# Low edge products and the second bias on 64 rows each of the TensorE array

## The edit

The low edge products (`w_edge_lo`) read only rows 0 to 63, the high part of the edge features. The bias product reads only rows 64 to 127, where `half_share` is 2/64 and `b2_parts` holds the high part in rows 64 to 95 and the low part in rows 96 to 127. The bias product of chunk c - 1 moves from `core` into `edge_inputs(c)`, where its two matmuls alternate with the two low products of z, followed by the gate's two low products. The last chunk's bias stays in `core`. `start` and `stop` are given once a bank instead of once a half bank. The product of the low part of the features with the low part of the weights is no longer made.

```diff
--- before.py
+++ after.py
@@ -104,6 +104,7 @@
             w2_hi = sb(l0, "w2_hi", [P, 2, HID], f32r)
             w2_lo = sb(l0, "w2_lo", [P, 2, HID], f32r)
             b2_parts = sb(l0, "b2_parts", [2 * SHARES, HID], f32r)
+            half_share = sb(l0, "half_share", [2 * SHARES, P], f32r)
             ea_in = sb(l0, "ea_in", [P, SLOTS, CHUNK], f32)
             ea_parts = sb(l0, "ea_parts", [P, SLOTS, CHUNK], f32r)
             relu_hi = sb(l0, "relu_hi", [P, 2, 2 * CHUNK], f32r)
@@ -588,6 +589,7 @@
         def _(act):
             s = nc.scalar
             act.wait_ge(consts, 1)
+            s.mul(half_share[:], ones_c[0:2 * SHARES, 0:P], 2 / SHARES)
             s.mul(share[:], ones_c[0:2 * SHARES, 0:P], 1 / SHARES).then_inc(act_consts, 1)
             act.wait_ge(w_in, 9 * 16)
             s.copy(w_node_hi[:], w_node[:]).then_inc(w_hi_done, 1)
@@ -833,7 +835,8 @@
             dve.wait_ge(w_hi_done, 4)
             v.tensor_tensor(w_node_lo[:], w_node[:], w_node_hi[:], ALU.subtract).then_inc(w_lo_done, 1)
             v.tensor_tensor(w_edge_lo[:], w_edge[:], w_edge_hi[:], ALU.subtract)
-            v.tensor_tensor(b2_parts[SHARES:, :], b2_sb[SHARES:, :], b2_parts[SHARES:, :], ALU.subtract)
+            low = slice(SHARES + SHARES // 2, 2 * SHARES)
+            v.tensor_tensor(b2_parts[low, :], b2_sb[low, :], b2_parts[low, :], ALU.subtract)
             v.tensor_tensor(w2_lo[:], w2_sb[:], w2_hi[:], ALU.subtract).then_inc(w_lo_done, 1)
 
             def row_statistics(rows, w):
@@ -1266,29 +1269,37 @@
 
 
                 pe.wait_ge(ea_lo_done, c + 1)
+                high, low = slice(0, EDGE_DIM), slice(EDGE_DIM, 2 * EDGE_DIM)
                 for m in range(2):
                     to = bank[c % 2][:, m * CHUNK:(m + 1) * CHUNK]
                     for i in range(2):
-                        tr(to[:, i * P:(i + 1) * P], gath[:, slot, i, m * P:(m + 1) * P], i == 0, False)
+                        tr(to[:, i * P:(i + 1) * P], gath[:, slot, i, m * P:(m + 1) * P], m == 0 and i == 0, False)
                     mm(to, w_edge_hi[:, m * P:(m + 1) * P], ea_parts[:, slot, :], False, False)
-                    last = mm(to, w_edge_lo[:, m * P:(m + 1) * P], ea_parts[:, slot, :], False, True)
+                for i in range(2):
+                    mm(bank[2 + c % 2][:, i * HID:(i + 1) * HID], ea_parts[:, slot, i * P:(i + 1) * P], w_edge_hi[:, HID:], i == 0, False)
+                after(pe, msg_done, c - 2)
+                for m in range(2):
+                    last = mm(bank[c % 2][:, m * CHUNK:(m + 1) * CHUNK], w_edge_lo[high, m * P:(m + 1) * P], ea_parts[high, slot, :], False, m == 1)
+                    if c >= 1:
+                        mm(bank[4 + (c - 1) % 2][:, m * HID:(m + 1) * HID], half_share[low, :], b2_parts[low, :], m == 0, False)
                 last.then_inc(z_ready, 1)
                 for i in range(2):
-                    to = bank[2 + c % 2][:, i * HID:(i + 1) * HID]
-                    mm(to, ea_parts[:, slot, i * P:(i + 1) * P], w_edge_hi[:, HID:], True, False)
-                    last = mm(to, ea_parts[:, slot, i * P:(i + 1) * P], w_edge_lo[:, HID:], False, True)
+                    last = mm(bank[2 + c % 2][:, i * HID:(i + 1) * HID], ea_parts[high, slot, i * P:(i + 1) * P], w_edge_lo[high, HID:], False, i == 1)
                 last.then_inc(gate_ready, 1)
 
             def core(n):
                 pe.wait_ge(relu_lo_done, n + 1)
+                if n == CHUNKS - 1:
+                    pe.wait_ge(msg_done, n - 1)
+                    for i in range(2):
+                        mm(bank[4 + n % 2][:, i * HID:(i + 1) * HID], half_share[SHARES:, :], b2_parts[SHARES:, :], i == 0, False)
                 for i in range(2):
                     to = bank[4 + n % 2][:, i * HID:(i + 1) * HID]
-                    mm(to, share[:], b2_parts[:], True, False)
                     for c in range(2):
                         tile = slice(c * CHUNK + i * P, c * CHUNK + (i + 1) * P)
                         mm(to, relu_hi[:, n % 2, tile], w2_hi[:, c, :], False, False)
                         mm(to, relu_hi[:, n % 2, tile], w2_lo[:, c, :], False, False)
-                        last = mm(to, relu_lo[:, n % 2, tile], w2_hi[:, c, :], False, c == 1)
+                        last = mm(to, relu_lo[:, n % 2, tile], w2_hi[:, c, :], False, i == 1 and c == 1)
                 last.then_inc(core_ready, 1)
 
             def sum_messages(b):
```

## The program it belongs to

```python
ei = jnp.concatenate([x[src], edge_attr], axis=-1)      # 256 + 64 features
core = jnp.maximum(ei @ W1 + b1, 0.0) @ W2 + b2
gate = jax.nn.sigmoid(ei @ Wg + bg)
msg = gate * core
agg = jax.ops.segment_sum(msg, dst, num_segments=x.shape[0])
```

## Baseline

| | |
|---|---|
| median of three runs | 1885.41 us (1884.04 to 1888.03) |
| the profiled execution | 1886.16 us, span 1884.4 us |
| PE (matmuls) busy | 1573.4 us, 83% |
| PEld (weight loads) busy | 1409.5 us, 75% |
| DVE (VectorE) busy | 1498.6 us, 80% |
| ACT (ScalarE) busy | 1204.8 us, 64% |
| POOL (GpSimd) busy | 988.4 us, 52% |
| granted TensorE clock, mean | 0.938 |

### Its profile

The page is one execution under the profiler, slowest core; times in us unless marked ns, Lnnn a source line. Parts: engine busy times, 40 slices in busy tenths (PEclk is TensorE's granted clock), DMA queues, the critical chain, the costliest instruction groups (busy, mean ns, idle before and its releaser), DMA issues. The chain is left out here.

```text
span 1884.4 us, 40302 instructions
## 1 busy us (share of the span) xinstructions
PE 1573.4 (83%) x10541; PEld 1409.5 (75%) x10541; DVE 1498.6 (80%) x3330; ACT 1204.8 (64%) x2883; POOL 988.4 (52%) x1072
## 2 busy tenths in 40 slices
PE   6979999999999999993755888788878877878874
PEld 3769999999999999971645766667667666766653
DVE  5559998999899998978754877877877887887866
ACT  1458888888788888853532656565566655656663
POOL 0446555665555655525645455555555555555316
PEclk9989999999999999997887999999998998999977
DMA  4456666666666666620158566666666666666622
GB/s 122 157 172 187 179 182 174 186 184 183 173 178 183 183 180 177 180 70 29 74 224 268 140 185 182 183 184 190 184 186 182 185 176 178 194 182 189 226 95 94
DMA packets 158122, 319.42 MB, mean 170 GB/s; under 512 B 29479, under 2 KB 96776, under 8 KB 157412
## 3 DMA queue, kind: packets, MB, share of 16 engines
q0 software_dynamic: 66560, 219.06, 41.1%
q1 hardware_dynamic: 91364, 98.01, 16.7%
HBM read 291.90 MB, written 25.06 MB: 168 GB/s over the span
## 5 line engine op out<-in xcount | busy, mean ns | idle before, releaser
L477 POOL DMA_INDIRECT gath<-edge_in_tab,idx x392 | 415.5, 1060 | 293.1 <-issue 159.4
L1181 PE MATMUL bank<-weighted,hot 128*128 128x260 f32 x880 | 254.8, 416 | 68.9 <-ACT hot L725 45.8
L490 POOL DMA_INDIRECT kept_more<-kv_tab,idx x176 | 173.2, 984 | 156.2 <-issue 59.4
L1181 PEld LDWEIGHTS bank<-weighted,hot 128*128 128x128 f32 x880 | 161.4, 203 | 97.6 <-ACT hot L725 55.3
L1181 PE MATMUL bank<-w_lo,relu_hi 128*128 128x256 f32 x784 | 222.8, 284 | 0.0
L1181 PE MATMUL bank<-w_hi,relu_lo 128*128 128x256 f32 x784 | 222.5, 284 | 0.0
L1181 PE MATMUL bank<-w_hi,relu_hi 128*128 128x256 f32 x784 | 222.1, 283 | 0.0
L490 POOL DMA_INDIRECT hs<-kv_tab,idx x132 | 133.6, 1012 | 106.6 <-PE bank L1181 49.7
L490 POOL DMA_INDIRECT xs<-kv_tab,idx x132 | 130.2, 986 | 95.9 <-DVE weighted L1089 42.0
L632 ACT ACTIVATE relu_hi<-bank 128x512 fp32r<-128x512 f32 x196 | 117.3, 598 | 95.3 <-PE bank L1181 67.7
L929 DVE TENSOR_TENSOR msg_lo<-msg,msg_hi 128x512 fp32r<-128x512 f32 x196 | 136.2, 695 | 32.3 <-ACT msg_hi L643 26.0
(11 more groups left out here) (270 smaller groups left out, 4992.2 us busy)
## 6 DMA issues: line engine op xcount, KB each, us to landing
block_row<-row_tab SPq DMA_DIRECT2D x440, 64.0 KB
ea_in<-in_ea SPq DMA_DIRECT2D x392, 64.0 KB
kv_tab<-qkv_row SPq DMA_DIRECT2D x26, 258.0 KB, 2.4
edge_in_tab<-node_row SPq DMA_DIRECT2D x26, 256.0 KB, 2.0
gath<-edge_in_tab,idx POOLq DMA_INDIRECT x392
xs<-in_x SPq DMA_DIRECT2D x1, 3328.0 KB, 15.3
rows_tab<-xs SPq DMA_DIRECT2D x1, 3328.0 KB, 11.1
rows_tab<-hs SPq DMA_DIRECT2D x1, 3328.0 KB
```

Source lines behind the costliest of these rows:

```text
L477: g.indirect_dma_start(gath[:, q, i, :], None, edge_in_tab, bass.IndirectOffsetOnAxis(ap=idx[:, half, q, i:i + 1], axis=0)).then_inc(gath_ ...
L490: g.indirect_dma_start(kept(u, 0, KVW)[:, i, :], None, kv_tab, bass.IndirectOffsetOnAxis(ap=idx1[:, half, u % BATCH, i:i + 1], axis=0)).th ...
L1181: return nc.tensor.matmul(out_, lhsT=lhs, rhs=rhs, start=start, stop=stop)
```

## A guess before measuring

TensorE was taken to bound the edge stage at 3.66 us a chunk. Two stops cost 0.38 us, less 0.24 us saved: 0.14 us x196 = 27 us slower, near 1912 us; predicted 1910 us, range 1855 to 1942.

## On the chip

Slower: a run takes 0.75% more time than it did.

The changed kernel takes 1903.29 us (median of 11 runs, 1899.55 to 1914.17); the kernel before, run beside it, 1889.49 us (11 runs, 1882.29 to 1897.21). The ratio is 1.0075, 95% interval 1.0052 to 1.0098: slower by 0.75%, some 14 us. A second measurement on another chip gave 1.0092 (1.0062 to 1.0122).

A forecast was written before the change was run, and what follows sets the result against it.

The forecast's parts named there:

- the pairs run side by side and save 0.24 us: Edge stage: two pairs of 64-row matmuls a chunk overlap, saving 2 x 0.12 = 0.24 us, 47 us over 196 chunks.
- each change stops the stream: TensorE's edge stream: each change between 128 and 64 rows costs 0.12 to 0.24 us, likeliest 0.19; two a chunk, 0.38 us.
- the stream's 0.14 us a chunk goes into the time whole: Edge stage: stops of 0.38 us less 0.24 us saved make each of 196 chunks 0.14 us longer, 27 us slower.
- TensorE's own pace: Edge stage: TensorE, busy 295.35 of 300 us, sets the pace at 3.66 us a chunk; VectorE comes next at 3.31 us.
- the added wait: Wait on msg_done in the edge stage: should be free, as VectorE does that product ahead of the low edges.
- The way to the other side: Edge stage: short stops, weight loads slip in, all 47 us show, 3.42 us a chunk, about 1842 us; faster: chance 0.26.

## Looking back

### Why the prediction had the side right, and which step was off

- **Main cause of the slower time.** The changed kernel goes at the pace of TensorE's stream, and that stream is longer. Going from 128-row to 64-row matmuls and back holds TensorE for 0.19 to 0.20 us each time, twice a chunk: about 0.38 us, against 0.24 us saved by the two pairs. The usual chunk grows from 3.532 to 3.680 us, 29 us in all; of that, 0.133 us a chunk go away when all products are made of 128 rows again in the same order (3.547 us). With four changes a chunk instead of two it was 4.087 us and the kernel 4.1% slower than before. Of the 29 us some 16 come back because TensorE's waits shrink at the same time, and 0.75%, some 14 us, shows.
- **What is not shown: how the 0.75% divides between the row use and the new order.** With all products of 128 rows in the same order the kernel was still 0.45% slower than before (0.19 to 0.71%), as its waits had grown to 0.167 us a chunk. So taking the changes of rows out shortens the stream but doesn't bring the time back. A kernel with the 64-row pairs and z as early as before wasn't run.
- **That the pairs run side by side and save 0.24 us: right.** Both matmuls of a pair start within 0.003 us. With the bias in the same half as the low products, the chunk took 0.240 us more. The Trainium skill, TensorEngine Tiling (Array Packing), Key Properties, says that different tiles "can execute LdWeights and Matmul in parallel"; the trace agrees, with both the loads (401.16 and 401.17 us) and the matmuls (401.17 us both).
- **That each change stops the stream, estimated at 0.19 us: right.** The late starts are 0.21 and 0.22 us going in and 0.21 and 0.22 us going out, instead of 0.12 each: 0.19 us a change. The reading came from the prologue of the kernel before, where 98-row and one-row f32 matmuls alternate and each change costs some 0.27 us. The step from 0.27 down to 0.19 us was not worked out, so that it fits so closely is in part luck. The same section of the skill says that "Changing tiling mode (not just tile) drains the TensorE"; the trace agrees: the first weight load behind a change starts together with its matmul (401.83 us both), while in the stream it runs 0.12 us ahead.
- **The step that failed: that the stream's 0.14 us a chunk goes into the time whole, 27 us.** The stream grew by 0.148 us, 29 us in all, but the kernel only by 14 us. The prediction took 3.66 us a chunk, with TensorE busy for 98%, as TensorE's own pace. The usual chunk was 3.53 us, and 0.13 us in the mean were waits, nearly all of the product with W2 for relu_lo (the low part of relu(z), which VectorE makes), hidden in part because matmul records overlap. With a longer stream in the same order the waits are shorter: 0.167 us a chunk at 3.547 us, 0.046 at 3.680 and 0.023 at 3.920 (the bias in the same half as the low products). Against the kernel before they fell by 0.08 us, which gives back 16 us. So the forecast of 1910 us was some 10 us above 1899.5 us, which is 1.0075 times the first median of 1885.41 us.
- **A term that was left out: the order.** The changed kernel makes the low products of z behind the gate's high ones, so z is complete two products later, and relu_lo has less time before it is wanted. The prediction gave this nothing; of the reordering it priced only the added wait, as free. The bias moved alone, with its wait, is 0.6% faster than before (1882.92 against 1894.21 us). The later z alone is 0.55% slower (1903.45 us); both together, with 128 rows, 0.45% slower. In the changed kernel the longer stream hides most of this: its waits are 0.05 us a chunk, against 0.17 us with 128 rows in the same order. The costs of order and of row use therefore don't add up. That relu_lo is the link shows in the starts: where the first product with W2 comes late, it starts 0.055 us after relu_lo has ended. That the later z makes it late more often is read from four kernels that differ in order; relu_lo itself wasn't made longer or shorter in any run.
- **The way to the other side (short stops, so that the whole 47 us are gained) was priced right, but its condition wasn't met.** With the bias products left out of the kernel before, which frees the same 0.24 us without a change of rows, a chunk took 3.42 us in the mean and the kernel 2.4% less, 46 us. VectorE at 95% busy did not hold it. (47 us less than 1885 us are 1838 us and not the 1842 us that the prediction gave for it.)

### What to carry to other kernels

Before using half of the array's rows, count the changes between full and half rows and read the price of one from the starts of the matmuls around any such change that the kernel already has: here a pair saved 0.12 us and a change cost 0.19 to 0.20 us, so by these numbers, as an estimate, a visit to half rows and back pays only with more than three pairs in it. And take an engine's pace from the median distance of its starts in a repeated piece, with the mean beside it: the difference is waiting, and part of it can go when the engine's own stream gets longer (here 0.08 of 0.13 us). Where a wait stands between two engines, independent work moved ahead of the wait (here the bias, 0.6%) can pay by itself.

### What the runs showed of the hardware that was not expected

- The stop at a change of rows is spread over two matmuls: the first starts 0.09 us late and the second 0.10 us late again, and no weight load runs ahead of the first (load and matmul both start at 401.83 us). The stop is 0.20 us from 128 to 64 rows as from 64 to 128 (0.407 us for two more changes).
- Matmuls of 64 rows that follow each other in one half keep the 0.12 us of 128-row ones (404.57, 404.69, 404.81 us): fewer rows alone save nothing.
- TensorE was 295 of 300 us busy by its records while its chunks were 0.13 us, 3.6%, above the stream's own length: the share of busy records, each 0.28 us long at a distance of 0.12 us, hides short waits.
